# Causal attention with scores computed by query for the maximum and by key for the exponential, two heads row tiled

**Trace summary.** One profiled execution on the slowest core, in us unless ns is written; L12 is line 12 of the kernel. 1 busy time (PEld: TensorE's weight loads), 2 busy tenths in 40 slices (PEclk: granted clock), 3 DMA queues, 4 the chain that ended last, 5 costly groups with the idle time before them and its releaser, 6 DMA issues. The chain is left out here.

```text
span 1832.5 us, 33654 instructions
## 1 busy us (share of the span) xinstructions
PE 1546.3 (84%) x9069; PEld 1063.1 (58%) x9071; DVE 1184.9 (65%) x2633; ACT 898.2 (49%) x2080; POOL 741.8 (40%) x1008
## 2 busy tenths in 40 slices
PE   2799999999999999999999999999945399989800
PEld 1566666665666666566666666666623387766600
DVE  5666666667666666766667666666666665666853
ACT  2665666565666656566666656666634131111100
POOL 0433433333343443334344333433300377727475
PEclk6899999999999999999999999999977699999955
DMA  3600000000000000000000000000022114646432
GB/s 100 276 1 1 0 0 0 1 2 3 1 0 0 0 1 1 3 1 0 0 0 1 2 1 1 0 0 0 1 68 71 34 58 127 184 133 174 139 80 58
DMA packets 86665, 69.64 MB, mean 38 GB/s; under 512 B 7552, under 2 KB 78752, under 8 KB 86560
## 3 DMA queue, kind: packets, MB, share of 16 engines
q1 hardware_dynamic: 78080, 50.64, 8.9%
q0 software_dynamic: 8192, 16.79, 3.3%
q10 hardware_dynamic: 288, 0.92, 0.1%
HBM read 32.67 MB, written 35.65 MB: 37 GB/s over the span
## 5 line engine op out<-in xcount | busy, mean ns | idle before, releaser
L387 POOL TENSOR_SCALAR probs<-probs,row_inv 128x512 f32<-128x512 f32 (+7 forms) x512 | 391.1, 764 | 765.3 <-DVE row_inv L725 753.7
L647 ACT ACTIVATE probs<-ps_s,neg_max 128x512 f32<-128x512 f32 (+7 forms) x512 | 381.4, 745 | 322.9 <-DVE neg_max L737 317.7
L737 DVE TENSOR_REDUCE neg_max<-ps_s 128x1 f32<-128x512 f32 (+7 forms) x512 | 386.5, 755 | 184.0 <-PE ps_s L445 175.9
L457 PE MATMUL ps_pt<-ident,probs 128*128 128x128 f32 x2304 | 343.1, 276 | 6.0 <-ACT pt L588 5.6
L442 PE MATMUL ps_s<-k_st,q_hi 128*128 128x512 f32 (+2 forms) x768 | 312.8, 407 | 26.9 <-ACT probs L647 14.2
L457 PEld LDWEIGHTS ps_pt<-ident,probs 128*128 128x128 f32 x2304 | 268.9, 141 | 91.0 <-issue 36.2
L445 PE MATMUL ps_s<-k_st,q_lo 128*128 128x512 f32 (+2 forms) x768 | 309.1, 403 | 0.0
L474 PE MATMUL ps_o<-pt,v_two 128*64 128x512 f32 (+3 forms) x1536 | 289.9, 498 | 0.0
L588 DVE COPY pt<-ps_pt 128x128 f32<-128x128 f32 (+3 forms) x384 | 185.1, 482 | 84.7 <-PE ps_pt L457 78.9
L588 ACT COPY pt<-ps_pt 128x512 f32<-128x512 f32 (+3 forms) x384 | 203.5, 530 | 44.1 <-PE ps_pt L457 44.1
L442 PEld LDWEIGHTS ps_s<-k_st,q_hi 128*128 128x128 f32 x768 | 145.2, 189 | 124.2 <-issue 63.5
(11 more groups left out here) (214 smaller groups left out, 2253.2 us busy)
## 6 DMA issues: line engine op xcount, KB each, us to landing
sorted_h<-zeros SPq DMA_DIRECT2D x24, 512.0 KB, 5.5
rows<-sorted_h SPq DMA_DIRECT2D x48, 256.0 KB, 3.3
sorted_y<-y_rows SPq DMA_DIRECT2D x48, 256.0 KB, 2.2
xs<-in_L_attn_x_BSE SPq DMA_DIRECT2D x4, 512.0 KB, 7.1
raw<-in_L_ffn_gate_w SPq DMA_DIRECT2D x8, 256.0 KB, 3.1
raw<-in_L_ffn_up_w SPq DMA_DIRECT2D x8, 256.0 KB, 3.7
raw<-in_L_ffn_down_w SPq DMA_DIRECT2D x8, 256.0 KB, 4.3
sorted_h<-h,slot POOLq DMA_INDIRECT x128, 2.2
```

The costliest lines, as they stand in the source:

```text
L387: nc.gpsimd.tensor_scalar(pr, pr, row_inv[:, k:k + 1], 1.0, ALU.mult, ALU.mult).then_inc(norm_done, 1)
L457: last = tr(ps_pt[e][:, k, :], probs[:, u % (LAG + 1), (k0 + k) * P:(k0 + k + 1) * P], ident[:])
L647: nc.scalar.activation(probs[:, k, 0:n], ps_s[:, i % 2, 0:n], ACT.Exp, bias=neg_max[:, k:k + 1], accum_out=row_sum[:, k:k + 1]).then_inc(e ...
L737: nc.vector.tensor_reduce(neg_max[:, k:k + 1], ps_s[:, i % 2, 0:n], AX.X, ALU.max, negate=True).then_inc(max_done, 1)
```

**Starting point.**

| | before |
|---|---|
| time, median of 3 runs | 1835.25 us (1834.71 to 1836.7) |
| span of the profiled execution | 1832.5 us |
| PE busy, whole span | 1546.3 us (84%), 9069 matmul records |
| attention, 92 to 1375 us: PE busy | 1212.14 of 1283 us, 7099 records |
| the same: DVE, ACT, POOL busy | 843.84, 778.85, 474.53 us |
| routing and experts, 1375 to 1832 us: PE busy | 290.86 of 457 us |

**Computes.**

```python
q = einsum('BSE,EHK->BSHK', h, w_q); k = einsum(... w_k); v = einsum(... w_v)
logits = einsum('BSHK,BMHK->BSHM', q, k) / sqrt(64)
probs = softmax(logits + causal_mask, axis=3)          # over the keys
attn = einsum('BSHM,BMHK->BSHK', probs, v)
x = x + ga * einsum('BSHK,EHK->BSE', attn, w_o)        # h = layernorm(x) * (1 + ca) + sa
...                                                    # then the experts
```

**Modification.** The scores of both heads of a pair are now computed together, as two row tiles: a head's 64 rows of queries and keys lie on partitions 0 to 63 or 64 to 127, and each matmul contracts 64 rows. They are computed twice. `scores` computes them by query (three fp32r terms) for the maximum only. The maxima are split in two parts, transposed (`turn_max`) and copied to `shift`. `scores_t` computes the scores by key (keys on the partitions, queries along the row; three terms, and a fourth that adds the negated maximum through a matrix of ones), ScalarE takes the exponential of them, and the result is the right-hand side of the value matmul as it stands. GpSimd zeroes the upper triangle of diagonal blocks and adds the exponentials of all key tiles up; `add_lanes` sums them over the partitions with a matrix of ones, and `divide` divides the output of the value matmul, instead of the weights before it. The high and low parts of the projection weights are made once ahead of the attention, and each projection now makes both heads' rows. A pass has 12 steps instead of 16 units; the maxima of the next pair are computed in the passes of the current one.

```diff
-UNITS = 2 * TILES
-LAG = 3
+UNITS = [(ch, kb) for ch in range(CH) for kb in range(CT * (ch + 1))]
+STEPS = len(UNITS)
+MAXIMA = [(t, 0, (t + 1) * P, True) for t in range(CT)] + [
+    m for t in range(CT, TILES) for m in ((t, 0, BANK, False), (t, BANK, (t + 1) * P - BANK, True))]
+PROJECT_AT = (0, 1, 3, 4)
+RING = 4
+M_AT, PV_AT = 2, 2
...
-        ps_s = ps("ps_s", [P, 2, 2 * BANK])
-        ps_pt = [ps("ps_pt0", [P, CT, P]), ps("ps_pt1", [P, CT, P])]
+        ps_st = ps("ps_st", [P, 2, 2, BANK])
+        ps_mx = ps("ps_mx", [P, 2, BANK])
         ps_o = ps("ps_o", [P, BANK])
         ps_p = ps("ps_p", [P, BANK])
...
+                        if kb >= CT * ch:
+                            d = slot[:, :, off:off + P]
+                            nc.gpsimd.affine_select(out=d, in_=d, compare_op=ALU.is_ge, fill=0.0, base=0,
+                                                    pattern=[[0, 2], [1, P]], channel_multiplier=-1).then_inc(kept, 1)
...
+                        nc.gpsimd.tensor_tensor(total[:, :, off:BANK], before[:, :, off:BANK], slot[:, :, off:BANK],
+                                                ALU.add).then_inc(added, 1)
...
-                def transposes(it, u):
-
-                    pe.wait_ge(norm_done, it * UNITS + u + 1)
...
+                def scores_t(it, par, u):
+
+                    ch, kb = UNITS[u]
+                    wait(exp_done, it * STEPS + u - 1)
...
+                    off = min(first_query(ch, kb), BANK - 2 * P)
+                    ks, qs = slice(kb * P, (kb + 1) * P), slice(ch * BANK + off, (ch + 1) * BANK)
+                    terms = ((k_hi[:, par, ks], q_hi[:, par, qs]), (k_hi[:, par, ks], q_lo[:, par, qs]),
+                             (k_lo[:, par, ks], q_hi[:, par, qs]), (ones_r[:], shift[:, qs]))
+                    for n, (keys, queries) in enumerate(terms):
+                        for hd, rows in enumerate(heads):
+                            last = mm(ps_st[:, u % 2, hd, off:BANK], keys[rows], queries[rows], start=n == 0,
+                                      stop=n == len(terms) - 1)
+                    last.then_inc(st_full, 1)
+
+                def scores(it, par, m):
+
+                    t, c0, n, diagonal = MAXIMA[m]
+                    wait(max_done, it * STEPS + m)
...
+                    for k, (queries, keys) in enumerate(terms):
+                        for hd, rows in enumerate(heads):
+                            last = mm(ps_mx[:, hd, 0:width], queries[rows], keys[rows], start=k == 0,
+                                      stop=k == len(terms) - 1)
...
+                def turn_max(it, n):
+
+                    wait(neg_done, it * CH + n + 1)
+                    for t in range(CT):
+                        last = tr(ps_p[:, t * P:(t + 1) * P],
+                                  f32(turned_max[:, n * CT + t].rearrange("p a c -> p (a c)")), ident[:])
...
+                def add_lanes(it, par, ch):
+
+                    wait(added, it * ADDS + adds_through(CT - 1 if ch == 0 else STEPS - 1))
+                    for hd, cols in enumerate(heads):
+                        last = mm(ps_p[cols, :], ones_c[:], sums[:, 0 if ch == 0 else 1 + par, hd, :], start=True, stop=True)
+                    last.then_inc(sum_full, 1)
+
+                def output(it, p, ch):
+
+                    wait(ot_done, it * CH + ch + 1)
+                    mm(ps_p[:], wot[:, p, :], ot[:, ch, :], start=True, stop=True).then_inc(op_full, 1)
...
+                    for i in range(STEPS):
+                        if cur:
+                            scores_t(it, par, i)
+                        m = i - M_AT
+                        if m >= 0 and nxt:
+                            scores(it + 1, 1 - par, m)
...
+                        if i == 6 and prv:
+                            output(it - 1, (r - 1) % PAIRS, 1)
+                        if i == 8 and cur:
+                            output(it, p, 0)
...
+                        v = i - PV_AT
+                        if v >= 0 and cur:
+                            values(it, p, v, b * (2 * PAIRS) + r // 2 * 4 + 4)
...
+                        if i == 5 and prv:
...
+                            add_lanes(it - 1, 1 - par, 1)
+                        if i == 7 and cur:
...
+                            add_lanes(it, par, 0)
...
+                def exponentials(it, u):
...
+                    wait(st_full, it * STEPS + u + 1)
+                    wait(pv_full, it * STEPS + u + 1 - RING)
+                    wait(added, it * ADDS + reads_done(u - RING))
+                    nc.scalar.activation(probs_t[:, u % RING, :, off:BANK], ps_st[:, u % 2, :, off:BANK], ACT.Exp
+                                         ).then_inc(exp_done, 1)
...
+                def maxima(it, m):
+                    t, c0, n, diagonal = MAXIMA[m]
+                    wait(m_full, it * STEPS + m + 1)
...
+                    nc.vector.tensor_reduce(part_max[:, :, m], ps_mx[:, :, 0:n], AX.X, ALU.max, negate=True
+                                            ).then_inc(max_done, 1)
...
+                def divide(it, ch):
+                    wait(sum_full, it * CH + ch + 1)
+                    wait(raw_done, it * CH + ch + 1)
+                    wait(op_full, it * CH + ch + 1 - CH)
+                    nc.vector.reciprocal(ot[:, ch, :], ps_p[:]).then_inc(inv_done, 1)
+                    wait(inv_done, it * CH + ch + 1)
+                    nc.vector.tensor_tensor(ot[:, ch, :], ot_raw[:, ch, :], ot[:, ch, :], ALU.mult).then_inc(ot_done, 1)
```

More of the change, by code:

```diff
@@ L64, in __call__, with first_query, diagonals_through, adds_through @@
         self.eng.wait_ge(self.sem, self.n)
[L67 to L99, removed]
+def first_query(ch, kb):
+    return max(0, kb - CT * ch) * P
+def diagonals_through(u):
+    return sum(kb >= CT * ch for ch, kb in UNITS[:u + 1])
+def adds_through(u):
+    return sum(kb > 0 for _, kb in UNITS[:u + 1])
+def reads_done(u):
+    if u < 0:
+        return reads_done(u + STEPS) - ADDS
+    return adds_through(u if UNITS[u][1] > 0 else u + 1)
 def adaln(nc, x, w_q, w_k, w_v, w_o, router_w, router_bias, gate_w, up_w, down_w, sgate_w, sup_w, sdown_w,
@@ L281, in attention @@
         attn_t = sb("attn_t", [P, S])
[L283 to L289, removed]
+        v_two = sb("v_two", [P, 2, TILES, 2, P])
+        k_hi, k_lo = sb("k_hi", [P, 2, S], F32R), sb("k_lo", [P, 2, S], F32R)
+        q_hi, q_lo = sb("q_hi", [P, 2, S], F32R), sb("q_lo", [P, 2, S], F32R)
+        shift = sb("shift", [P, S], F32R)
+        part_max, least = sb("part_max", [P, 2, STEPS]), sb("least", [P, 2, CT])
+        turned_max = sb("turned_max", [P, TILES, 2, KQ], F32R)
+        probs_t = sb("probs_t", [P, RING, 2, BANK])
+        sums = sb("sums", [P, 1 + 2, 2, BANK])
+        ot_raw, ot = sb("ot_raw", [P, CH, BANK]), sb("ot", [P, CH, BANK])
         zeros = sb("zeros", [P, ZERO_COLS])
@@ new lines, in attention, with sequences @@
+        op_full, acc_done = sem("op_full"), sem("acc_done")
+        attn_full, x_done, x_added, h_steps = sem("attn_full"), sem("x_done"), sem("x_added"), sem("h_steps")
+        inv_done = sem("inv_done")
+        pool_waits = sem("pool_waits")
+        def sequences(eng, one_pass):
+            one_pass(0, -1, False, True, False, False)
+            one_pass(0, 0, True, True, False, False)
+            one_pass(0, 1, True, True, True, False)
+            with eng.Fori(0, B - 1) as b:
+                for r in range(2, PAIRS + 2):
+                    one_pass(b, r, True, True, True, r == PAIRS - 2)
+            for r in range(2, PAIRS - 1):
+                one_pass(B - 1, r, True, True, True, False)
+            one_pass(B - 1, PAIRS - 1, True, False, True, False)
+            one_pass(B - 1, PAIRS, False, False, True, False)
@@ L351, in attention @@
+        heads = [slice(0, KQ), slice(KQ, P)]
         with nc.Block() as block:
@@ L362, in wait @@
                 def wait(on, value):
[L365 to L394, removed]
@@ L396, in _, with one_pass @@
-                stage_weights(0, 0, 0)
-                stage_weights(0, 0, 1)
-                sequences(pool, pair)
+                    if not isinstance(value, int) or value > 0:
+                        pool.wait_ge(on, value)
+                        pool.sem_inc(pool_waits, 1)
+                def one_pass(b, r, cur, nxt, prv, turn):
+                    it = b * PAIRS + r
+                    for u in range(STEPS if cur else 0):
+                        ch, kb = UNITS[u]
+                        off = first_query(ch, kb)
+                        slot = probs_t[:, u % RING]
+                        total = sums[:, 0 if ch == 0 else 1 + r % 2]
+                        wait(exp_done, it * STEPS + u + 1)
+                        if kb >= CT * ch:
+                            d = slot[:, :, off:off + P]
+                            nc.gpsimd.affine_select(out=d, in_=d, compare_op=ALU.is_ge, fill=0.0, base=0,
```

(254 more changed lines are left out.)

379 lines of the change are left out of this document (138 added, 241 removed).

**Effect.** Run time went up by 29.2%.

The kernel takes 2373.49 us (2370.82 to 2375.31, 4 runs), against 1835.97 us before on the same chip: 1.2924 times as long, 95% interval 1.2905 to 1.2942. The range ahead ended at 2010 us. The profiled execution has a span of 2373.1 us.

The account below looks back on a forecast made before the run. TensorE was taken as the bound, its work net +0.2 us a pair; waits on the division brought +3.2 us a pair less overlap, 85 to 100 us over 32 pairs, giving 1920 us, range 1830 to 2010.

Parts of the forecast that it names:

- The range ahead: Whole kernel: the time was predicted at 1920 us, range 1830 to 2010; chance of slower by over 0.2% was 0.76.
- TensorE is the bound before, and the change leaves its work the same (net +0.2 us a pair): Attention: TensorE busy 772 of 800 us; score passes +6.6, sums, maxima, shapes more; transposes -7.1, projections -2.8; net +0.2 us.
- The 37.7 us of the prediction: TensorE's work in each pair of heads before the change, out of 39.1 us a pair, counting 222 matmul records.
- The reciprocal of 128x512 takes 3.4 us, by the slope between 1 and 32 elements: Division on VectorE: 156 ns for 128x1 and 353 ns for 128x32 give 6.35 ns an element, 3.4 us for 128x512.
- Multiply and hand-overs add 0.9 us, so TensorE waits 2.4 us twice a pair: Output matmul: division with multiply and hand-overs takes 4.3 us, 1.9 us of scores precede it, TensorE stands 2.4 us.
- These waits are the only new ones: TensorE's path: only the division was named as new, two 2.4 us waits a pair; GpSimd's adds stay under the pair's time.
- A wait costs its own length (+3.2 us a pair, 85 to 100 us in all): Division waits replace most of 1.4 us idleness: +3.2 us a pair less what overlaps, 85 to 100 us over 32 pairs.
- If row tiles did not overlap it would be 500 us slower: Score passes on TensorE: row tiles running one after another would make the kernel 500 us slower; held unlikely.
- Its best case of 36.5 us a pair: Attention: division waits absorbed and shape changes free, 36.5 us a pair, kernel at 1770 us; chance of faster 0.21.

**Why the prediction was right in direction and far too low.**

The main cause: after the change TensorE waits for VectorE three times in each pair of heads, twice 3.9 us for the division and once 2.2 us behind the split of the maxima, and behind each of them its clock is at the 1.2 GHz level for some microseconds (0.51, 0.50 and 0.55 of full clock over the 6.4, 4.5 and 3.8 us measured). A pair went from 39.9 to 56.5 us. Of the 16.6 us, 9.0 are idle time (10.4 in place of 1.4), 0.8 are more work, and 6.9 are the clock (rounded): TensorE is busy 46.1 us a pair, and the same matmuls take 39.3 us at full clock, as the run with a copy in place of the reciprocal and no additions on GpSimd measured. That run took 1867.6 us, where the changed kernel takes 2373.5 and the old one 1836.0.

- **TensorE is the bound before, and the change leaves its work the same (net +0.2 us a pair).** Nearly right. Two row tiles ran at once, a step of 512 columns each 0.23 us, and the work at full clock came to 39.3 us in place of 38.5: +0.8. The removed transposes and projections pay for the second score pass but for about 1 us. (The 37.7 us of the prediction rest on 222 records a pair; the attention has 226.)
- **The reciprocal of 128x512 takes 3.4 us, by the slope between 1 and 32 elements.** Right: 3.358 us.
- **Multiply and hand-overs add 0.9 us, so TensorE waits 2.4 us twice a pair.** This term was mis-sized: the wait was 3.9 us. The multiply took 2.2 us, because both its inputs lie in SBUF and GpSimd was adding exponentials from SBUF at that moment. With one input in PSUM it took 0.69 us and the wait was 2.4 us, the figure that I had; with both in SBUF but the additions gone it took 0.69 us too. This agrees with the contention that the Trainium skill describes ("SBUF — State Buffer", "Who interferes with whom"). I had judged GpSimd's additions only by whether their sum fits into the pair's time, not by whom they hold up.
- **These waits are the only new ones.** Wrong: VectorE's small operations that split the maxima meet the additions too. One on 8 elements a lane took 1.5 us with the additions, also where the reciprocal was a copy, and 0.17 without them, and TensorE waited 2.2 us for what comes after it, 0.8 without the additions.
- **A wait costs its own length (+3.2 us a pair, 85 to 100 us in all).** This is the step that failed most, because the clock is not in it, and the clock is 6.9 us a pair. With a copy for the reciprocal TensorE's idle time fell by 7.2 us a pair, and the kernel took 1992.2 us: 11.9 us a pair less. With the two waits filled by 28 matmuls a pair whose results nobody reads, and the division as slow as ever, it took 2213.1 us, 160 us less, at a granted clock of 0.98 in place of 0.85. The profile of the old kernel already showed the price. Its clock was 1.00 on average from 100 to 1340 us, with 61 waits of 0.4 to 0.5 us on average; but three times, where one batch follows another, TensorE waited 3.2 us, and behind two of these waits the clock was 0.50 and 0.69 over the next 4 us, behind the third 1.00. From the views of waits (100 to 1340 us: total us, times, longest) and by windows (start:end, length, busy us and records of PE, PEld, DVE, ACT and POOL, granted clock, DMA), kernel before:

```profile
PE ps_s L442 <- DVE ht_lo L688: 9.7, 3, 3.2
...
356.40:360.40 4.00, 4.00 (x10) 2.46 (x11) 1.11 (x2) 0.89 (x2) 0.00 (x0) 0.50 0.00 0
678.40:682.40 4.00, 3.96 (x16) 2.65 (x16) 1.97 (x4) 1.47 (x3) 0.60 (x1) 0.69 0.00 0
999.10:1003.10 4.00, 3.93 (x21) 2.84 (x22) 2.60 (x5) 1.38 (x4) 0.80 (x1) 1.00 0.00 0
```

- **If row tiles did not overlap it would be 500 us slower.** The time came out near that figure for another reason: the timeline shows them overlapping.
- **The sums.** Two waits of 2.4 us in place of 1.4 us of idleness are +3.4 us a pair, and +3.6 with the 0.2 of work, where the prediction has +3.2. Its best case of 36.5 us a pair would give about 1752 us by its own 39.1, not 1770. Neither slip is large beside the 538 us.

The changed kernel also starts and ends its attention with passes that are only partly filled, which was left out of the sum. It shows in the run with neither reciprocal nor additions, 31.6 us above the old kernel. By windows, that run and then the old kernel, from the first score on:

```profile
64.10:110.00 45.90, 37.23 (x236) 24.14 (x238) 18.98 (x28) 12.05 (x19) 2.36 (x9) 0.82 0.39 158
64.10:110.00 45.90, 42.13 (x251) 29.74 (x251) 30.00 (x62) 29.28 (x65) 17.90 (x26) 1.00 0.34 134
```

These 236 records are 0.85 of a pair, 34 us at the rate of 40.3 us a pair, so the opening costs 12 us; the old kernel's 251 are 1.11 pairs, 44 us at its rate, and cost 2. So about 10 of the 31.6 us are the opening and 0.4 us a pair are 13; the rest is not assigned. How the 6.9 us of clock divide over the three waits is known in part: with the copy, where only the wait for the maxima is left, TensorE is busy 41.2 us a pair, 1.9 above the 39.3 at full clock, so the two waits for the division account for about 5.

**What to carry to other kernels.**

Where TensorE is the bound, cost a new wait as its length plus the work that then runs at half clock: here 7.2 us a pair of waiting taken out gave back 11.9 us. Before putting work on GpSimd, look at which of VectorE's operations on the path read two SBUF operands beside it, and give them one operand in PSUM. Dividing a 128x512 block by a reciprocal costs 3.4 us against 0.16 us for the 128x1 of a row sum, so moving a normalisation behind a sum over partitions is not free even where it removes work; start it early enough that nothing waits.

**What the runs showed of the hardware that was not expected.**

- A VectorE operation on 128x8 elements took 1.51 us beside a GpSimd addition that reads SBUF, and 0.17 us without; one on 128x512 took 2.2 us against 0.69.
- Waits of the same length are not always followed by the same clock: of two waits of 2.37 and 2.36 us in one run, one was followed by a clock of 0.58 over the next 4.1 us, the other by 1.00 over the next 3.6 us. Waits of 3.7 and 4.2 us were followed by 0.51 and 0.50 over the next 6.4 and 4.5 us.
- 28 matmuls of 512 columns a pair, whose results nobody reads, made the kernel 160 us faster.
